# The first norm of a decoder layer, folded through its query, key and value product

## The edit

The input is also given channel-first, in f32 (`xT`), and goes straight into the product as stationary operand. The weights are centred once: their mean over the input channels, from a matmul with a matrix of 1/256, is subtracted, so that x need not be centred. The inverse root scales v in ScalarE's copy; for queries and keys it cancels in their own norm, save for the 1e-6, which is replaced by 1e-6 times the root of the variance (`eps1`). The product is two f32 matmuls per column group.

```diff
-        wqkv = carve_k([P, 2, KC, 3 * C], F16)
+        wqkv = carve_k([P, KC, 3 * C], F32)
-        xn1 = carve_k([P, NT, C], F32)
+        ...
-        xT = carve_k([P, 2, KC, T], F16)
+        xT = carve_k([P, KC, T], F32)
 # load_x
+                sp.dma_start(xT[:].rearrange("p k t -> p (k t)"),
+                             A["xT"][bass.ds(b, 1)].rearrange("o p n -> (o p) n")).then_inc(xT_loaded, 16)
 # batch, g == 0
-                        sp.wait_ge(xn1_ready, at(b, NT, NT))
+                        sp.wait_ge(rstd1_ready, at(b, 2, 2))
+                        sp.sem_inc(passed, 1)
+                        sp.wait_ge(qkv_done, at(b, NT, NT))
 # VectorE
-            def norm1_begin(b):
-            def norm1_end(b):
-            def norm1_low(b, i):
+            def norm1(b):
                 steps["front"] = 0
                 dve.wait_ge(x_loaded, at(b, 16, 16))
                 for i in range(NT):
+                    ins = nc.vector.bn_stats(stats1[:, i, :], x_in[:, i, :])
+                link(ins, "front", front_step, b, FRONT)
+                dve.sem_inc(passed, 1)
+                for i in range(NT):
+                    ins = nc.vector.bn_aggr(mv1[:, i, :], stats1[:, i, :])
+                link(ins, "front", front_step, b, FRONT)
+                dve.sem_inc(passed, 1)
+                nc.vector.tensor_scalar(var1[:, 0, :], mv1[:, :, 1], 1e-5, None, ALU.add)
+                nc.vector.tensor_scalar(var1[:, 1, :], mv1[:, :, 1], 1e-5, 1e-12, ALU.add, ALU.mult).then_inc(var1_ready, 1)
 # rope_inverse
-                link(nc.vector.tensor_scalar(qk_ss[:, u, :], qk_ss[:, u, :], 1e-6, None, ALU.add),
+                if i == 0:
+                    dve.wait_ge(rstd1_ready, at(b, 2, 2))
+                link(nc.vector.tensor_scalar(qk_ss[:, u, :], qk_ss[:, u, :], eps1[:, i:i + 1], None, ALU.add),
 # finish
                 divide(b, 0)
                 if more:
-                    norm1_begin(n)
+                    norm1(n)
                 take(b, 1)
-                if more:
-                    norm1_end(n)
                 divide(b, 1)
-                if more:
-                    for i in range(NT):
-                        norm1_low(n, i)
                 take(b, 2)
 # VectorE, at the start
-            norm1_begin(0)
-            norm1_end(0)
-            dve.wait_ge(wqkv_high, 1)
-            nc.vector.tensor_tensor(wqkv[:, 1], wqkv_in, wqkv[:, 0], ALU.subtract).then_inc(wqkv_low, 1)
-            for i in range(NT):
-                norm1_low(0, i)
+            dve.wait_ge(averaged, 1)
+            nc.vector.tensor_tensor(wqkv[:], wqkv_in,
+                                    ps[:, 0:2, :].rearrange("p b c -> p (b c)")[:, 0:3 * C].unsqueeze(1).to_broadcast([P, KC, 3 * C]),
+                                    ALU.subtract).then_inc(wqkv_ready, 1)
+            norm1(0)
 # ScalarE
-            def x_T(b, i):
-                ...
-                nc.scalar.copy(vaug[:, i, :, 0:D],
-                               ps[:, 5, 0:C].rearrange("p (h d) -> p h d", d=D)).then_inc(v_ready, 1)
+                if i == 0:
+                    sc.wait_ge(rstd1_ready, at(b, 2, 2))
+                nc.scalar.activation(vaug[:, i, :, 0:D], ps[:, 5, 0:C].rearrange("p (h d) -> p h d", d=D),
+                                     ACT.Identity, scale=rstd1[:, i:i + 1]).then_inc(v_ready, 1)
 # GpSimd
-            def root1(b, i):
-                inverse_root(i, var1_ready, at(b, NT, i + 1), rstd1_ready)
+            def root1(b):
+                pool.wait_ge(var1_ready, at(b, 1, 1))
+                pool.sem_inc(passed, 1)
+                for z, dst in ((0, rstd1), (1, eps1)):
+                    nc.gpsimd.tensor_tensor(dst[:], var1[:, z, :], halves[:, z:z + 1].to_broadcast([P, NT]), ALU.pow).then_inc(rstd1_ready, 1)
 # TensorE
-            def tr1(b, i):
-                ...
+            for dst, cols in ((ps[:, 0, :], slice(0, 2 * C)), (ps[:, 1, 0:C], slice(2 * C, 3 * C))):
+                for k in range(KC):
+                    ins = nc.tensor.matmul(dst, averager[:], wqkv_in[:, k, cols], start=(k == 0), stop=(k == KC - 1))
+            ins.then_inc(averaged, 1)
 # qkv
-                pe.wait_ge(xT_low_ready, at(b, NT, i + 1))
+                if i == 0:
+                    pe.wait_ge(xT_loaded, at(b, 16, 16))
-                    n = 0
                     for k in range(KC):
-                        for a, w in ((0, 0), (0, 1), (1, 0)):
-                            ins = nc.tensor.matmul(dst, xT[:, a, k, i * P:(i + 1) * P], wqkv[:, w, k, cols],
-                                                   start=(n == 0), stop=(n == 5))
-                            n += 1
+                        ins = nc.tensor.matmul(dst, xT[:, k, i * P:(i + 1) * P], wqkv[:, k, cols],
+                                               start=(k == 0), stop=(k == KC - 1))
 # finish
-                    for i in range(NT):
-                        tr1(n, i)
                     pe.wait_ge(exp_done, at(b, 2 * H, 2 * H))
                     qkv(n, 0)
```

More of the change, by code:

```diff
@@ L117, in decoder_kernel @@
         xn = carve_k([P, NT, C], F32)
-        xn1 = carve_k([P, NT, C], F32)
+        carve_x = carver(carve_k([P, NT * C * 2], F16))
+        stats1 = carve_x([P, NT, 6], F32)
+        mv1 = carve_x([P, NT, 2], F32)
+        var1 = carve_x([P, 2, NT], F32)
+        rstd1 = carve_x([P, NT], F32)
+        eps1 = carve_x([P, NT], F32)
+        halves = carve_x([P, 2], F32)
+        averager = carve_x([P, P], F32)
         res = carve_k([P, NT, C], F32)
@@ L269, in decoder_kernel @@
         root_ready = sem("root_ready")
[L270 to L275, removed]
+        xT_loaded = sem("xT_loaded")
+        averaged = sem("averaged")
+        wqkv_ready = sem("wqkv_ready")
         qkv_done = sem("qkv_done")
@@ L320, in decoder_kernel @@
         passed = sem("passed")
-        CONSTS = 11 * 16
+        CONSTS = 12 * 16
         AHEAD = 7
@@ L404, in _ @@
             load_x(0)
-            for dst, src in ((ident[:], A["ident"]), (wqkv_in, A["wqkv"])):
-                sp.dma_start(dst, src).then_inc(first_in, 16)
+            sp.dma_start(wqkv_in, A["wqkv"]).then_inc(first_in, 16)
             for dst, src in ((cos, A["cos"]), (sin, A["sin"]), (normw, A["normw"])):
                 sp.dma_start(dst[:], src).then_inc(tables_in, 16)
-            for dst, src in ((identh, A["identh"]), (mask, A["mask"]),
+            for dst, src in ((ident, A["ident"]), (identh, A["identh"]), (mask, A["mask"]),
                              (gatew, A["gatew"]), (gateb, A["gateb"]),
@@ L504, in link @@
                 dve.wait_ge(signal, at(b, per, steps[kind]))
-            FRONT, NORM, DIVIDE = NT * 4, NT * 4, NG * 2
+            FRONT, NORM, DIVIDE = NT * 2 + 2, NT * 4, NG * 2
             def moments(src, i, kind, signal, b, per, ready):
@@ L517, in normalize @@
                                         ALU.subtract, ALU.mult).then_inc(ready, 1)
-            def norm1_begin(b):
+            def norm1(b):
                 steps["front"] = 0
                 dve.wait_ge(x_loaded, at(b, 16, 16))
-                for i in range(2):
-                    moments(x_in, i, "front", front_step, b, FRONT, var1_ready)
-            def norm1_end(b):
                 for i in range(NT):
[L528 to L531, removed]
-            def norm1_low(b, i):
[L535 to L538, removed]
+                    ins = nc.vector.bn_stats(stats1[:, i, :], x_in[:, i, :])
[7 more added lines that the diff above has]
+                nc.vector.tensor_scalar(var1[:, 1, :], mv1[:, :, 1], 1e-5, 1e-12, ALU.add, ALU.mult).then_inc(var1_ready, 1)
             def rope_in(b, i):
@@ L714, in finish @@
                 if more:
-                    if False:
-                        for i in range(NT):
-                            norm1_low(n, i)
                     rope_in(n, 0)
@@ L1005, in _ @@
         def _(sc):
-            def x_T(b, i):
-                sc.wait_ge(tr1_done, at(b, NT, i + 1))
-                nc.scalar.copy(xT[:, 0, :, i * P:(i + 1) * P],
-                               ps[:, 3 + i % 2, 0:C].rearrange("p (k t) -> p k t", k=KC)).then_inc(xT_ready, 1)
             def qkv_out(b, i, before):
@@ L1098, in finish @@
                 if more:
-                    for i in range(NT):
-                        x_T(n, i)
                     qkv_out(n, 0, b)
@@ L1136, in finish @@
                 norm3_T(b, 1)
[L1138 to L1141, removed]
             sc.wait_ge(cleared, 4)
@@ L1205, in _ @@
         def _(pool):
-            nc.gpsimd.memset(minus_half[:], -0.5).then_inc(cleared, 1)
+            nc.gpsimd.memset(averager[:], 1.0 / C).then_inc(cleared, 1)
+            nc.gpsimd.memset(halves[:, 0:1], -0.5)
+            nc.gpsimd.memset(halves[:, 1:2], 0.5)
+            nc.gpsimd.memset(minus_half[:], -0.5)
             nc.gpsimd.memset(aug[:], 0.0).then_inc(cleared, 1)
             pool.wait_ge(cleared, 2)
+            pool.sem_inc(passed, 1)
```

(28 more changed lines are left out.)

## The computation

```python
def _layernorm(x, axis=-1, eps=1e-05):
    m = jnp.mean(x, axis=axis, keepdims=True)
    v = jnp.var(x, axis=axis, keepdims=True)
    return (x - m) / jnp.sqrt(v + eps)

x = x + attn(_layernorm(x), W_kqv, W_proj, q_norm_w, k_norm_w)
#   kqv = x @ W_kqv.T; k and q are rotated, then w * (k / (rms(k) + 1e-6)) per head; softmax; @ W_proj.T
x = x + xattn(_layernorm(x), ctx, ctx, ctx)      # (gelu(x @ ctx.T) * (x @ ctx.T)) @ ctx
x = x + ffn(_layernorm(x), ...)                  # top 2 of 8 experts, and a shared one
```

## The kernel as it stood

| what | value |
|---|---|
| median of 3 runs | 1543.36 us (1536.65 to 1546.04) |
| the profiled execution's own time | 1544.13 us |
| its span | 1542.4 us |
| mean granted TensorE clock | 0.941 of full speed |
| busy: TensorE matmul / weight load | 1324.1 us (86%) / 886.4 us (57%) |
| busy: VectorE / ScalarE / GpSimd | 1020.8 (66%) / 676.6 (44%) / 652.1 us (42%) |
| chain that ended last | TensorE 46%, issue 21%, VectorE 14%, GpSimd 9%, DMA 4%, ScalarE 3% |

### Its profile

How to read it: one execution, slowest core, us unless ns; L and a number is a source line. 1 busy time by engine, 2 the same in 40 slices (tenths; PEclk the granted TensorE clock), 3 DMA queues, 4 the chain that set the end, 5 groups by cost and what they waited for, 6 DMA issues and landing times.

```text
span 1542.4 us, 33307 instructions
## 1 busy us (share of the span) xinstructions
PE 1324.1 (86%) x9722; PEld 886.4 (57%) x9723; DVE 1020.8 (66%) x2770; ACT 676.6 (44%) x1310; POOL 652.1 (42%) x1117
## 2 busy tenths in 40 slices
PE   3779888888798887987878799886999999999993
PEld 2336345354363453634535476554888888888883
DVE  7877788779777887788764564433555655555562
ACT  4454654545536536455362565653322323232230
POOL 5251441523515315235051237774355555454551
PEclk9799898998998989989999899998999999999997
DMA  3000302103003021030030435553232322323234
GB/s 133 15 1 14 111 0 69 55 0 123 1 14 110 0 85 38 0 123 0 25 140 14 168 135 131 158 125 124 35 48 48 47 45 48 44 48 48 48 46 124
DMA packets 60621, 97.99 MB, mean 64 GB/s; under 512 B 7583, under 2 KB 51053, under 8 KB 58045
## 3 DMA queue, kind: packets, MB, share of 16 engines
q1 hardware_dynamic: 43533, 76.80, 15.6%
q0 software_dynamic: 17024, 20.53, 8.6%
HBM read 70.11 MB, written 31.60 MB: 66 GB/s over the span
## 4 chain that ended last, share of the span: by engine, by line
PE 46%; issue 21%; DVE 14%; POOL 9%; DMA 4%; ACT 3%; DVEq 1%; POOLq 0%; ACTq 0%; SPq 0%
PE ps L1720 14%; PE ps L1706 13%; PE ps L1453 4%; POOL slot_dram L1303 4%; DMA work_region<-in_wu 3%; PE ps L1419 3%; DVE ps L619 3%; POOL rstd L1214 2%; PE ps L1390 2%; DVE work_region L619 2%; PE ps L1441 2%; PE ps L1639 2%; POOL weights_region L1310 2%; PE ps L1624 1%; PE ps L1694 1%
## 5 line engine op out<-in xcount | busy, mean ns | idle before, releaser
L1196 ACT ACTIVATE work_region<-ps,bup 128x256 f32<-128x256 f32 x312 | 131.0, 471 | 319.8 <-PE ps L1706 316.5
L619 DVE CUSTOM_DVE_ANT_0 ps<-ps,work_region 128x512 f32<-128x512 f32 (+3 forms) x512 | 233.7, 525 | 10.7 <-PE ps L1419 10.6
L1250 POOL TENSOR_SCALAR_AFFINE_SELECT weights_region<-weights_region 128x128 f32<-128x128 f32 x512 | 137.9, 296 | 208.9 <-ACT weights_region L1058 208.5
L1720 PE MATMUL ps<-weights_region,work_region 128*128 x1872 | 218.8, 273 | 5.2 <-issue 1.0
L1706 PE MATMUL ps<-work_region,weights_region 128*128 128x256 f16 x1872 | 212.7, 274 | 1.1 <-DVE work_region L962 1.1
L1058 ACT ACTIVATE weights_region<-ps 128x512 f32<-128x512 f32 (+1 forms) x256 | 166.9, 698 | 88.9 <-PE ps L1441 85.0
L1720 PEld LDWEIGHTS ps<-weights_region,work_region 128*128 128x128 f16 x1872 | 176.8, 98 | 38.3 <-issue 17.1
L1706 PEld LDWEIGHTS ps<-work_region,weights_region 128*128 x1872 | 184.1, 98 | 23.5 <-issue 1.4
L1214 POOL TENSOR_TENSOR rstd<-mv,minus_half 128x1 f32<-128x1 f32 x96 | 61.4, 642 | 266.7 <-DVE mv L513 266.7
L1349 POOL DMA_INDIRECT res_dram<-work_region,g_dest x78 | 134.3, 1722 | 80.1 <-DVE work_region L984 62.2
L1419 PE MATMUL ps<-weights_region 128*128 128x512 f16 (+3 forms) x512 | 135.4, 353 | 31.0 <-DVE work_region L619 29.0
(11 more groups left out here) (150 smaller groups left out, 2071.3 us busy)
## 6 DMA issues: line engine op xcount, KB each, us to landing
work_region<-in_x SPq DMA_DIRECT2D x16, 512.0 KB, 5.6
weights_region<-in_ctx SPq DMA_DIRECT2D x8, 1024.0 KB, 5.6
weights_region<-in_ctxT SPq DMA_DIRECT2D x8, 1024.0 KB, 7.7
work_region<-in_wu SPq DMA_DIRECT2D x8, 1024.0 KB, 7.2
work_region<-in_wd SPq DMA_DIRECT2D x8, 1024.0 KB, 8.9
x_dram<-work_region SPq DMA_DIRECT2D x8, 512.0 KB, 3.0
xh_dram<-work_region SPq DMA_DIRECT2D x8, 512.0 KB, 2.9
xt_dram<-work_region SPq DMA_DIRECT2D x8, 512.0 KB, 3.9
```

Source lines behind the costliest of these rows:

```text
L619: ins = nc.vector.tensor_tensor_reduce(ps[:, 3 + r, c:c + w], ps[:, 3 + r, c:c + w], mask[:, T - w:T], 1.0, -BIG, ALU.add, ALU.max, mx[:, ...
L1196: nc.scalar.activation(m_gelu[:, q % 2, f % 2, :], ps[:, q, (f % 2) * MB:(f % 2 + 1) * MB], ACT.Gelu, bias=bup[:, bass.ds(e, 1), f:f + 1]. ...
L1250: ins = nc.gpsimd.affine_select(out=v, in_=v, compare_op=ALU.is_ge, fill=0.0, base=0, pattern=[[1, P]], channel_multiplier=-1)
L1720: ins = nc.tensor.matmul(ps[:, 4 + u, i * C:(i + 1) * C], a[:, f, i * P:(i + 1) * P], weights[:, 1, w, bass.ds(e, 1), f * C:(f + 1) * C].r ...
```

## Measured

Slower: a run takes 0.67% more time than it did.

| | before | after |
|---|---|---|
| median | 1543.53 us (1536.65 to 1546.04, 6 runs) | 1553.77 us (1551.04 to 1556.35, 6 runs) |
| ratio, 95% interval | | 1.0067, 1.0053 to 1.0081 |
| profiled execution, its span | 1544.13, 1542.4 us | 1553.25, 1551.5 us |
| busy TensorE matmul / VectorE | 1324.1 / 1020.8 us | 1343.0 / 994.7 us |
| mean granted TensorE clock | 0.941 | 0.941 |

The account below looks back on a forecast made before the run. The prediction took TensorE's order to bound the front of each of the seven later batches; 1543.4 us plus 5 for the fourth products plus 2 at the start made 1550 us, range 1536 to 1560.

Parts of the forecast that it names:

- The first product can start about 1.45 us earlier: Front of each of the seven later batches: without transposes and casts, the product starts just after the last exponentials, about 1.45 us earlier.
- The VectorE work that goes is mostly slack: Front of each later batch: the VectorE time taken out is mostly slack; no size given.
- An f32 product takes 2.80 us, an f16 one 2.11: First two products of each later batch: f32 gives back 2 x 0.7 = 1.4 us, so the second ends where it did.
- The fourth product's 0.7 us: Before the second norm's transposes: passes through ScalarE's copies to the cross-attention's first matmul, 0.7 us per batch, 5 us in all.
- The start costs about 2 us: Kernel start: VectorE waits for the weights and TensorE's averages before the norm, an estimated 2 us more.
- The rival: Chain up to the projections: f32 products hidden, 1.45 us kept per batch, 10 us, some 1533 us; over 1% faster had chance 0.10.

## Afterwards

### Why the prediction was right in direction and range, and where its steps failed

The prediction was 1550 us, 1536 to 1560, most likely no change of over 1%; measured were 1553.77 us, 0.67% slower than before. The measured outcome has one main reason and two additions. The reason that nothing was won: the f32 product gives back on the same chain what the removed front had won. The first product starts 1.35 us earlier in each batch; two products of 2.84 us instead of 2.11 stand between that start and everything that follows. With these two products cut to the old length by leaving out a part of their sum, and nothing else, a batch that no fall of the clock disturbed took 100.6 us instead of 101.8 and the kernel 1546.02 us, a ratio of 1.0035 to before. The additions: 2.8 us at the start, and some 4.4 us that go with TensorE at half clock, mostly on attention values.

- *The first product can start about 1.45 us earlier, since only the exponentials hold it.* Held: 1.35 us, and the wait named there is ScalarE's exponentials.
- *The VectorE work that goes is mostly slack.* Held: VectorE lost 26 us in all, and the batch did not shorten; in one middle batch VectorE now waits 4.33 us for the first product's copies, where it waited 0.83.
- *An f32 product takes 2.80 us, an f16 one 2.11; two of them return 1.4 us, so the second ends where it did.* Held nearly: 2.84 us each, and the second product's end moved by 0.10 us. What VectorE does next moved by 0.23, and the batch with it: 101.82 instead of 101.59. Of the other 0.13, 0.06 is the addition of the new `eps1` (0.23 us instead of 0.17) and 0.08 a longer wait behind the reciprocal (0.28 instead of 0.20). The Trainium skill, TensorE: Matmul & The Clock Gate, section Weight-path perf modes, says that the fast weight load is not used for f32 weights. The trace agrees in that a load of this product took 192 ns in f32 and 100 in f16; behind passes of 0.23 us and more it stays hidden, as the 2.84 us against the sum of 2.80 show.
- *The fourth product's 0.7 us pass through ScalarE's copies to the cross-attention, 0.7 us per batch, 5 us in all.* This is the step that failed. The cross-attention does begin 0.64 us later relative to the third projection, but its fifth hidden tile waits for VectorE, which first normalises the next batch's keys and queries and waits 1.47 us for GpSimd there; the tile's wait fell from 0.78 to 0.26 us. With the fourth product alone at the old length the wait returned to 0.77 and the batch still took 101.83 us. So the steady loss is 0.23 us per batch, some 1.5 us in all, and arises between the second product and the third projection.
- *The start costs about 2 us.* Undersized: 2.4 to 3.6 us in three traces. With the first norm put ahead of the centring, the time from the first product to the first scores fell by 2.06 us: GpSimd's two roots (2.05 us) and its clearing of v (1.76 us) had moved behind the centring. The rest is the first product's start at 15.0 to 16.2 us instead of 14.2 to 14.3, behind averages that took 4.4 to 5.5 us.
- *The clock was in no term of the sum.* Of the 8.7 us by which the first phase grew, 2.8 are the start and about 1.5 the steady batches; the remaining 4.4 go with half clock, mostly on values: groups of 2.36 us took 3.7 to 4.0, in one or two middle batches and in the last one, in all three traces after the change and in neither of two before. Before, the clock fell from the projections on instead, where the wait of the fifth hidden tile takes most of it up. Two profiles with the fourth product at the old length show the falls there again, eight against one. That the place moved is shown; that it moved because TensorE is busier between the projections is argued. Moving it back saved nothing that is clear of noise: the kernel with the fourth product so shortened took 1549.94 against 1552.84 us, with overlapping intervals, and in its trace the first phase took 846.0 us, as after the change. In the last batch TensorE's work is the same before and after, and its values still ran at half clock; why is open. The Trainium skill, the same page, section What's actually happening, says that the gate's window runs free of the program, so that the same kernel meets it at varying phases. The traces agree in that three profiles of one kernel show one, two and two such batches; they do not show the window.

The sum came near by luck, because two errors offset each other: 5 us for a term that is 1.5, and nothing for a clock that took 4.4. The rival, 1533 us with the 1.45 us kept, did not come, since its condition, f32 products hidden, fails for the first two.

### What to carry to other kernels

Before removing work in front of a product, price what the product becomes in its new form for each place where it stands: here the first two tiles are on the chain and the fourth is behind a wait of 0.78 us, so equal terms of 0.7 us were worth 0.6 and nothing, as long as nothing else needed that wait. Follow a delay to the next engine that waits for somebody else before it is summed over the batches. And when an input of the setup comes later, look at what else is queued behind it in program order on each engine: one moved call took 2.06 us off the way from the first product to the first scores.

### What the runs showed of the hardware that was not expected

GpSimd's power on 128x4 took 1.02 us (2.05 for two), where 128x1 takes 0.64: four columns in one instruction are cheaper than four instructions, but not free. The eight f32 matmuls of the averages took 5.50 us in one trace and 4.38 in another, where a product of the same shapes later takes 2.84. The granted clock reads 1.00 in that stretch only because the trace's clock records begin later: the first, a rise to full clock, stands at 14.77 us in the first of these traces, behind all averages, and at 11.84 us in the other. Passes of 256 columns follow each other every 0.43 us in the first, and every 0.22 us behind the rise in the other. By these rows the averages ran at half clock up to that rise.

Falls to half clock between the attention's openings, all recorded as equally long in the first seven batches, cost by where they fell: about 1.6 us at the values, and 0.3 to 0.6 from the projections on, where before the change 1.6 us lost ahead of the cross-attention were followed by 1.3 us regained in it (14.80 instead of 13.19 us from projection to hidden, then 16.63 instead of 17.93). After the change the same fall, in the first batch of two traces, cost 0.9 us: 16.31 instead of 14.69, and then 16.63 instead of 17.28, only 0.65 regained. The longer fourth product, free by itself, had used up the wait that had hidden such falls.
